# Softmax exponentials per head on ScalarE, with the maximum as bias and the sum from the accumulator

## What was changed

The mask and scale step now yields negated scores, so that the minimum of a head is the negated maximum. The subtraction on GpSimd is gone: ScalarE takes the exponential head by head, as exp(-1 x negated score + bias) with that head's negated maximum as the bias. Its accumulator output writes the head's sum, and the sums on VectorE are gone with their semaphore. One ACTIVATE over 512 columns thus becomes four over 128.

```diff
-            caps.link(pool.memset(cap[:, :], UNMASKED))
-            caps.link(pool.affine_select(out=cap[:, :], in_=cap[:, :], compare_op=ALU.is_ge, fill=MASKED,
+            caps.link(pool.memset(cap[:, :], -UNMASKED))
+            caps.link(pool.affine_select(out=cap[:, :], in_=cap[:, :], compare_op=ALU.is_ge, fill=-MASKED,
...
-            def shift(g, u):
-                pool.wait_ge(s["m_done"], g * UNITS + u + 1)
-                m = sm[u % 3]
-                pool.tensor_tensor(m[:, :, :], m[:, :, :], top[u % 2][:, :].unsqueeze(2).to_broadcast([P, 4, P]),
-                                   ALU.subtract).then_inc(s["shifted"], 1)
...
                 for c in range(F0):
-                    for n, i in enumerate(units_of(c)):
-                        if i + 2 < UNITS:
-                            shift(g, i + 2)
-                        if n == 0 and c > 0 and ffn:
-                            lo(g + 1, c - 1)
+                    if c > 0 and ffn:
+                        lo(g + 1, c - 1)
...
-                dve.scalar_tensor_tensor(out=sm[u % 3][:, :, :], in0=s_ps[u % 4][:, :].rearrange("p (j k) -> p j k", j=4), scalar=SCALE,
+                dve.scalar_tensor_tensor(out=sm[u % 3][:, :, :], in0=s_ps[u % 4][:, :].rearrange("p (j k) -> p j k", j=4), scalar=-SCALE,
                                          in1=cap[:, :].unsqueeze(1).to_broadcast([P, 4, P]),
-                                         op0=ALU.mult, op1=ALU.min).then_inc(s["s_used"], 1)
+                                         op0=ALU.mult, op1=ALU.max).then_inc(s["s_used"], 1)
...
-                dve.tensor_reduce(top[u % 2][:, :], sm[u % 3][:, :, :], AX, ALU.max).then_inc(s["m_done"], 1)
-
-            def denominators(g, u):
-                b, j = divmod(u, 4)
-                dve.wait_ge(s["p_done"], g * UNITS + u + 1)
-                dve.tensor_reduce(den[:, b, 4 * j:4 * j + 4], pr[u % 2][:, :, :], AX, ALU.add).then_inc(s["den_done"], 1)
+                dve.tensor_reduce(top[u % 2][:, :], sm[u % 3][:, :, :], AX, ALU.min).then_inc(s["m_done"], 1)
...
             def attended(g, b):
-                dve.wait_ge(s["den_done"], g * UNITS + (4 * b + 4))
+                dve.wait_ge(s["p_done"], g * UNITS + (4 * b + 4))
...
-                denominators(g, i)
...
-                act.wait_ge(s["shifted"], g * UNITS + u + 1)
+                act.wait_ge(s["m_done"], g * UNITS + u + 1)
                 wait(act, s["pt_done"], g * UNITS + u - 1)
-                wait(act, s["den_done"], g * UNITS + u - 1)
-                act.activation(pr[u % 2][:, :, :], sm[u % 3][:, :, :], ACT.Exp).then_inc(s["p_done"], 1)
+                b, j = divmod(u, 4)
+                for k in range(4):
+                    ins = act.activation(pr[u % 2][:, k, :], sm[u % 3][:, k, :], ACT.Exp, bias=top[u % 2][:, k:k + 1], scale=-1.0,
+                                         accum_out=den[:, b, 4 * j + k:4 * j + k + 1])
+                ins.then_inc(s["p_done"], 1)
```

More of the change, by code:

```diff
@@ L1140, in tokens_block @@
                  "a_done b_done tanh_done silu_done h_done hi_done lo_done out_done ffn0_done "
-                 "s_done s_used m_done shifted p_done den_done pt_done pt_copied pt_copied_act mixed o_done ot_copied back_done attn_done "
+                 "s_done s_used m_done p_done pt_done pt_copied pt_copied_act mixed o_done ot_copied back_done attn_done "
                  "logits_done sig_done picked weighed ranked placed row_done scattered "
@@ L1291, in _ @@
                 ffn = g + 1 < GROUPS
-                for u in range(2):
-                    shift(g, u)
                 for c in range(F0):
-                    for n, i in enumerate(units_of(c)):
-                        if i + 2 < UNITS:
-                            shift(g, i + 2)
-                        if n == 0 and c > 0 and ffn:
-                            lo(g + 1, c - 1)
+                    if c > 0 and ffn:
+                        lo(g + 1, c - 1)
                     if g == GROUPS - 2 and c < E:
```

## What the kernel has to compute

```python
scores = jnp.einsum('bhqd,bhkd->bhqk', qh, kh) / math.sqrt(hd)
scores = jnp.where(causal[None, None], scores, -10000.0)
attn = jax.nn.softmax(scores, axis=-1)
out = jnp.einsum('bhqk,bhkd->bhqd', attn, vh)
```

## The kernel as it stood

| | us |
|---|---|
| median of 3 runs | 1137.27 |
| the profiled execution's own time | 1136.99 |
| its span in the profile | 1135.2 |
| TensorE matmuls busy | 981.2 (86%) |
| VectorE busy | 857.7 (76%) |
| ScalarE busy | 630.9 (56%) |
| GpSimd busy | 522.6 (46%) |

### One profiled run, no edit

One profiled execution on the slowest core, in us unless ns is written; L12 is line 12 of the kernel. 1 busy time (PEld: TensorE's weight loads), 2 busy tenths in 40 slices (PEclk: granted clock), 3 DMA queues, 4 the chain that ended last, 5 costly groups with the idle time before them and its releaser, 6 DMA issues. The chain is left out here.

```text
span 1135.2 us, 20252 instructions
## 1 busy us (share of the span) xinstructions
PE 981.2 (86%) x7310; PEld 444.2 (39%) x7340; DVE 857.7 (76%) x1326; ACT 630.9 (56%) x1069; POOL 522.6 (46%) x727
## 2 busy tenths in 40 slices
PE   6698969999998999988889998999888995697983
PEld 3244512222222222233344454445444453454541
DVE  8988879999998799966568845885788647854553
ACT  6699728889888788882224425432443153342440
POOL 4600524767666555015524534454578353442550
PEclk9899969999999899999999989999899987678996
DMA  5030042454445555308120004401079101013438
GB/s 190 10 103 1 29 148 87 131 163 136 138 152 164 142 188 155 104 29 165 52 49 20 21 27 117 98 11 38 33 112 143 49 33 61 1 67 105 131 108 296
DMA packets 91800, 108.02 MB, mean 95 GB/s; under 512 B 16675, under 2 KB 69046, under 8 KB 90678
## 3 DMA queue, kind: packets, MB, share of 16 engines
q1 hardware_dynamic: 72166, 74.70, 23.0%
q0 software_dynamic: 19536, 32.03, 10.7%
HBM read 75.57 MB, written 38.20 MB: 100 GB/s over the span
## 5 line engine op out<-in xcount | busy, mean ns | idle before, releaser
L754 DVE TENSOR_REDUCE maxima<-score_ps 128x2 f32<-128x1024 f32 x256 | 298.3, 1221 | 31.4 <-PE score_ps L792 30.9
L870 ACT ACTIVATE exp<-score_t_ps 128x512 f32<-128x512 f32 x512 | 278.4, 598 | 52.9 <-PE score_t_ps L810 42.6
L835 PE MATMUL mix_ps<-exp,weights_then_stacks 128*32 128x256 f32 x2048 | 174.5, 414 | 10.4 <-ACT mixed L884 10.4
L1272 POOL TENSOR_TENSOR masked<-masked,max 128x512 f32<-128x512 f32 x64 | 66.7, 1042 | 110.3 <-DVE max L1376 110.3
L792 PE MATMUL score_ps<-weights_then_stacks 48*128 48x512 f16 x512 | 103.4, 400 | 10.1 <-DVE maxima L754 6.6
L810 PE MATMUL score_t_ps<-weights_then_stacks 49*128 49x512 f16 x512 | 102.5, 396 | 7.0 <-DMA weights_then_stacks<-maxima_rows 3.6
L835 PEld LDWEIGHTS mix_ps<-exp,weights_then_stacks 128*32 128x32 f32 x2048 | 56.9, 149 | 108.6 <-issue 52.1
L1920 ACT ACTIVATE silu<-bank 128x512 f32<-128x512 f32 x44 | 26.2, 597 | 120.6 <-PE bank L1656 120.6
L400 PE MATMUL nf_acc<-w_step,w_diag 128*128 128x512 bf16 (+1 forms) x264 | 60.6, 383 | 16.5 <-POOL w_diag L271 9.8
L1681 PE MATMUL bank<-w3T,tile_rows 128*128 128x512 bf16 x248 | 69.8, 379 | 0.9 <-issue 0.7
L810 PEld LDWEIGHTS score_t_ps<-weights_then_stacks 49*128 49x128 f16 x512 | 25.5, 93 | 110.7 <-ACT exp L870 80.7
(11 more groups left out here) (243 smaller groups left out, 2013.2 us busy)
## 6 DMA issues: line engine op xcount, KB each, us to landing
weights_then_stacks<-pieces_dram SPq DMA_DIRECT2D x128, 96.0 KB, 2.3
mix_dram<-mixed SPq DMA_DIRECT2D x32, 256.0 KB, 2.4
pieces_dram<-tile_rows POOLq DMA_DIRECT2D x28, 256.0 KB, 2.8
experts<-in_e_w POOLq DMA_DIRECT2D x24, 256.0 KB, 5.5
w1T<-sorted_dram SPq DMA_DIRECT2D x39, 129.0 KB, 2.2
weights_then_stacks<-in_ctx_v SPq DMA_DIRECT2D x16, 256.0 KB, 3.8
experts<-mix_dram SPq DMA_DIRECT2D x4, 1024.0 KB
experts<-inv_sums_dram SPq DMA_DIRECT2D x4, 1024.0 KB
```

The lines of the kernel that those rows point to most:

```text
L754: dve.tensor_reduce(both, sps[s % 2][:, :, :], AX, ALU.max).then_inc(s_used, 1)
L835: ins = pe.matmul(mix_ps[32 * j:32 * j + 2 * R, cols], vt[b % 2][:, t, :, 4 * (g % 2) + j], ex[2 * t + j % 2][:, j // 2, cols], start=(r = ...
L870: act.activation(ex[s][:, a, :], stp[u % BANKS][:, :], ACT.Exp, scale=0.25).then_inc(st_used, 1)
L1272: pool.tensor_tensor(m[:, :, :], m[:, :, :], top[u % 2][:, :].unsqueeze(2).to_broadcast([P, 4, P]), ALU.subtract).then_inc(s["shifted"], 1)
```

## Timing with the edit

The kernel now needs 0.88% less time.

The change took the kernel from a median of 1140.7 us (5 runs, 1136.41 to 1143.94) to 1128.52 us (5 runs, 1127.13 to 1133.36). The ratio is 0.9912, 95% interval 0.9886 to 0.9938, which on 1140.7 us is 7 to 13 us faster. The forecast was 1127 us. The profiled execution after took 1133.36 us, the longest of its five; the one before took 1136.99 us. What the two traces differ by is therefore read by stretch, not from their spans.

A forecast was written before the change was run, and what follows sets the result against it. TensorE was taken to bound the first three groups and VectorE the fourth, where attention runs alone. From 1137.3 us, 7 us in the last group and 3 us in the others gave 1127 us, range 1119 to 1136.

The forecast's parts named there:

- TensorE bounds the three groups that run beside a feed-forward: First three groups: TensorE, busy 53.5 of 60, 58.2 of 61, 55.4 of 61 us, sets the time; 3 us gained.
- The step's reason: First three groups: TensorE's 14.9 us of idle time is partly waiting for VectorE's feed-forward step; 3 us of it taken.
- Of the 10.8 us that leave VectorE in the last group, 7 us are gained: Last group: VectorE sets the end; score waits and ScalarE's longer queue keep about a third of 10.8 us.
- ScalarE has the room: Each group: ScalarE gains 8 to 14 us of work, having been busy only 17 to 24 us of these stretches.
- Four exponentials take 1.1 us, perhaps 1.5 us with the accumulator's read: ScalarE, per unit of four heads: four 128-column exponentials at an estimated 275 ns each replace one of 0.625 us.
- The strongest way to end slower: ScalarE: short exponentials of 0.625 us add 30 us per group, delaying hyperbolic tangents for the feed-forward; about 1146 us.

## Looking back

### Why the time came out right, and which terms were wrong

The main cause: the change takes two steps out of every unit, a sum of 0.676 us on VectorE and a subtraction of 1.04 us on GpSimd, and without both the kernel is 20.1 us faster (ratio 0.9823, 0.9794 to 0.9852). It gives 12 us of that back on ScalarE, where the sums now come from the accumulator, and ends 8.0 us faster (0.9930, 0.9908 to 0.9952; in the first timing 0.9912, 0.9886 to 0.9938, 10 us). The forecast of 10 us less, 1127 us, met the median of 1128.52 us because a gain that was put too low and a price that was put too low cancelled: the number was luck in part. Of the 20 and the 12 us about 3 each go with TensorE's granted clock; executions at the same mean clock, 0.934, differ by 17 and 9 us.

- **TensorE bounds the three groups that run beside a feed-forward, and about 3 us of its idle time can be had there.** The net was right: in the three stretches, each from a group's first masking step to the start of its experts, idle time fell from 19.5 to 15.8 us in one trace of the change and to 15.6 us in another. But 3 us was not the limit: with sums and subtraction both left out and one exponential per unit it fell to 9.7 us. The step's reason holds, since the 9.9 us in which TensorE's first feed-forward product waited for VectorE's step went to none; new waits for ScalarE's copies, 2.0 us in each stretch and 6.0 us in all, took most of that back.
- **Of the 10.8 us that leave VectorE in the last group, 7 us are gained.** Too high for the change, which got 2.4 us in one trace and 4.4 in the other (53.7 to 51.4 and to 49.3 us), and too low for the steps taken out, which without ScalarE's price gave 8.9 us (44.8 us). The clock has a part in all three: the same 310 matmuls took 32.7 us before, 34.7 and 31.0 us with the change and 27.9 us without both steps, at mean granted clocks of 0.68, 0.61, 0.72 and 0.79. What failed was to let VectorE go on setting the pace there by itself. At one place of that stretch two units took VectorE 3.23 us and ScalarE, which had a copy more, 4.04 us. In the whole stretch VectorE waited 5.1 to 6.1 us for TensorE to turn the mixed values back, where it had waited 2.3 us before and waited 3.6 us without accumulators; and TensorE waited 1.39 us, once, for a ScalarE copy that stood behind the exponentials.
- **ScalarE has the room.** This is the step that failed most. By busy share it had it: 43 of 84 us in the first stretch. What it cost was order and delay: the copies that TensorE needs stand behind each unit's exponentials in ScalarE's fixed list. The price was 12 us. In the three stretches that ScalarE filled only by half, 5.9 us of it are idle time of TensorE, and the waits for these copies are as large: 6.0 us with the change, 2.4 us without the accumulators, none over 0.2 us with both steps left out and one long exponential. In the last stretch it is 4.5 us, 3.1 of them longer matmuls at a lower granted clock.
- **Four exponentials take 1.1 us, perhaps 1.5 us with the accumulator's read.** From start to start they took 4 x 0.385 = 1.54 us with the reads and about 1.18 us without, so the high end was about right. One of them lasted 390 ns, not the 275 ns interpolated between activations of 32 and of 256 columns. What the forecast did not separate is which part would cost time: with four exponentials, bias and no accumulators the kernel is 22.0 us faster than before (0.9807, 0.9779 to 0.9835), level with one long exponential, no subtraction and no sums. So the cut into four costs nothing that can be resolved, and the accumulators cost 12 to 14 us, some 9 us at an equal clock. Why 0.36 us per unit should cost so much, when the step from 0.52 us, where the copy follows one long exponential, to 1.18 us cost almost nothing, is not shown. That ScalarE's list becomes longer than VectorE's fits one place, but over the whole last stretch VectorE stays the busier, 34.7 against 32.7 us.
- **The sum from the accumulator is still better than on VectorE.** With the four exponentials kept and the sums put back on VectorE the kernel is only 4.2 us faster than before (0.9963, 0.9942 to 0.9984), about as with the subtraction alone left out (0.9960). Taken in that order, about half of the change's gain comes with the bias and half with moving the sums.
- **The strongest way to end slower, ScalarE at 0.625 us per short exponential.** It did not happen, as a head costs 0.385 us; but its mechanism, ScalarE late for others in spite of free time, is what the change paid for, though the waits were TensorE's for its copies, where the forecast had its hyperbolic tangents come late.

On the length of a short exponential, the page "ScalarE: Activation LUTs" of the Trainium skill (section "What ACT_TABLE_LOAD costs") gives about 280 ns + 0.833 ns per column for an activation with a bias by partition, 186 ns + 0.833 ns without, and an overlap of about 93 ns back to back. For 128 columns with a bias that is 387 ns and 294 ns from start to start; the traces agree, with 390 ns and 0.29 us where nothing is accumulated. By it an estimate for the four is 1.2 us before the accumulator's read, where the forecast had 1.1.

### What to carry to other kernels

When work is moved from one engine to another with a low busy share, look at what stands behind the moved work in the receiving engine's list and at who waits for it: here ScalarE was half idle and its longer list still cost 12 us. Two steps that limit the same loop need not be worth the sum of what each gives alone (9.4 and 4.6 us here, 20.1 together), so they are best tried together and apart. To price an offload, run it once with the receiving part left out; the change kept 8 of 20 us, which its own timing could not tell.

### What the runs showed of the hardware beyond that

Writing out the accumulator is an instruction of its own on ScalarE, 189 ns long; it moved the next exponential's start from 0.29 to 0.385 us after the one before.

TensorE's granted clock differed between traces in stretches whose instructions are the same. The stretch between the first and the second group, at experts and routing, took 30.4 to 30.5 us in four traces and 28.8 us in the four others; before the change (elapsed; PE, PEld, DVE, ACT, POOL; clock, DMA, GB/s):

```profile
670.15:700.62 30.47, 28.67 (x186) 17.62 (x185) 14.99 (x42) 18.15 (x31) 14.20 (x16) 0.89 0.20 70
```

and after:

```profile
672.62:701.41 28.79, 26.99 (x186) 16.82 (x185) 15.35 (x41) 18.14 (x31) 14.20 (x16) 0.94 0.21 74
```

The shorter one went with a mean granted clock of 0.94 of full speed instead of 0.89, a mean over time at its two levels of 1.2 and 2.4 GHz, and TensorE was busy 1.68 us less with as many matmuls. Which it was did not follow the kernel's speed: the kernel with neither sums nor subtraction had 30.4 us there, the one with the sums back on VectorE 28.8 us. The four traces with 28.8 us are those of the kernels with four short exponentials, the four others those with one long one; but between the third and the fourth group, 27.9 or 29.6 us, the traces do not divide that way. The first attention also began anywhere from 583.0 to 598.0 us. Such shifts are as large as the change's effect, and what decides them stays open here; they are the reason why the conclusions rest on the ratios and the waits, not on two spans.
